# A residual add moves from VectorE into the out-projection's PSUM bank, and the pieces of each chunk are placed anew

**Profile.** One profiled execution on the slowest core, in us unless ns is written; L12 is line 12 of the kernel. 1 busy time (PEld: TensorE's weight loads), 2 busy tenths in 40 slices (PEclk: granted clock), 3 DMA queues, 4 the chain that ended last, 5 costly groups with the idle time before them and its releaser, 6 DMA issues. The chain is left out here.

```text
span 5300.1 us, 72259 instructions
## 1 busy us (share of the span) xinstructions
PE 4696.6 (89%) x24243; PEld 3862.7 (73%) x24243; DVE 4105.3 (77%) x4002; ACT 3424.4 (65%) x6963; POOL 3392.9 (64%) x3845
## 2 busy tenths in 40 slices
PE   7888888888888888888888888888689999999999
PEld 5777767676777777676767776767568888888887
DVE  5999999999999999999999999999942221212121
ACT  7887888888878888888788888887522222222222
POOL 6988998999889888998899899988610000000000
PEclk8999999999999999999999999999789999999999
DMA  2111111111111111111111111111221010101010
GB/s 94 49 53 51 62 57 53 53 56 53 53 51 60 59 53 52 56 52 53 52 57 61 54 51 54 55 53 49 74 76 48 24 48 24 48 25 48 24 48 16
DMA packets 139305, 272.40 MB, mean 51 GB/s; under 512 B 12561, under 2 KB 46225, under 8 KB 138546
## 3 DMA queue, kind: packets, MB, share of 16 engines
q1 hardware_dynamic: 138936, 267.77, 15.7%
HBM read 216.86 MB, written 50.86 MB: 51 GB/s over the span
## 5 line engine op out<-in xcount | busy, mean ns | idle before, releaser
L355 POOL TENSOR_TENSOR dbh<-du,b_rep 128x1020 f32<-128x1020 f32 x1024 | 2411.7, 2355 | 121.2 <-PE h_tok L537 111.9
L1192 DVE TENSOR_TENSOR_SCAN dbh<-da,dbh 128x1024 f32<-128x1024 f32 x1024 | 2324.2, 2272 | 6.2 <-ACT da L954 6.2
L954 ACT ACTIVATE da<-delta,neg_a 128x255 f32<-128x255 f32 x4096 | 1700.4, 463 | 580.2 <-DVE dbh L1192 579.0
L537 PE MATMUL h_tok<-ident,dbh 128*128 128x128 f32 x8192 | 1201.1, 286 | 475.1 <-DVE y_t L1203 404.4
L537 PEld LDWEIGHTS h_tok<-ident,dbh 128*128 128x128 f32 x8192 | 939.1, 145 | 784.3 <-DVE dbh L1192 608.0
L1203 DVE SCALAR_TENSOR_TENSOR y_t<-h_tok,c_tok,y_t 128x512 f32<-128x512 f32 x1920 | 1323.2, 727 | 10.3 <-PE h_tok L537 8.8
L500 PE MATMUL ring<-xn,w_big 128*128 128x256 f32 x4096 | 1051.0, 397 | 31.4 <-ACT zs L902 26.8
L1556 DVE SCALAR_TENSOR_TENSOR g_lo<-g,wf,g_hi 128x512 fp32r<-128x512 f32 x256 | 192.3, 751 | 1070.2 <-ACT g_hi L1518 1070.2
L500 PEld LDWEIGHTS ring<-xn,w_big 128*128 128x128 f32 x4096 | 770.6, 199 | 152.2 <-ACT zs L902 34.3
L1514 ACT ACTIVATE g<-h_ps,early 128x512 f32<-128x512 f32 x256 | 176.1, 688 | 1014.9 <-PE h_ps L1462 1014.9
L319 POOL TENSOR_TENSOR cv<-cv,taps 128x512 f32<-128x512 f32 x384 | 489.1, 1274 | 41.5 <-ACT taps L884 26.5
(11 more groups left out here) (119 smaller groups left out, 4696.3 us busy)
## 6 DMA issues: line engine op xcount, KB each, us to landing
b_rep<-b_scr SPq DMA_DIRECT2D x512, 256.0 KB, 3.2
x_t<-in_x SPq DMA_DIRECT2D x32, 512.0 KB, 4.6
x<-in_x SPq DMA_DIRECT2D x32, 512.0 KB, 4.6
x_scr<-x SPq DMA_DIRECT2D x32, 512.0 KB, 4.3
tn_scr<-d SPq DMA_DIRECT2D x32, 512.0 KB, 3.7
tn<-tn_scr SPq DMA_DIRECT2D x32, 512.0 KB, 6.4
x2t<-x_scr SPq DMA_DIRECT2D x32, 512.0 KB, 5.4
out<-x2t SPq DMA_DIRECT2D x16, 1024.0 KB, 5.1
```

What stands on the lines that cost most here:

```text
L355: pool.tensor_tensor(slot[:, :, 1:T], du[:, half, :, 1:T], rep, ALU.mult)
L537: mm = pe.transpose(h_tok[:, ts, d * P:d * P + P], dbh[:, unit % HS, d, ts * P:ts * P + P], ident[:, :])
L954: last = act.activation(da[:, unit % DS, d, 1:T], delta[:, k % 2, HT * half + d, 1:T], ACT.Exp, scale=neg_a[:, HT * half + d, n:n + 1])
L1192: dve.tensor_tensor_scan(h, da[:, unit % DS].rearrange("p a t -> p (a t)"), h, 0.0, ALU.mult, ALU.add).then_inc(h_ready, 1)
```

**Old kernel.**

| | before |
|---|---|
| median of 3 runs | 5303.12 us (5300.42 to 5303.28) |
| profiled execution | 5301.86 us, span 5300.1 us |
| PE busy | 4696.6 us (89%) |
| DVE busy | 4105.3 us (77%) |
| ACT busy | 3424.4 us (65%) |
| POOL busy | 3392.9 us (64%) |
| mean granted TensorE clock | 0.965 of full speed |

**Reference program.**

```python
# x: (2, 512, 64, 64) f32, read as 2 images of 4096 tokens with 512 channels
xn  = layernorm over channels (twice: _ln_c, then ln_w / ln_b)
xin, z = split(xn @ in_proj_w.T)                 # 1024 inner channels each
xs  = silu(causal 4-tap depthwise conv(xin) + conv_b)
dt, Bm, Cm = split(xs @ x_proj_w.T)              # 32, 16, 16
delta = softplus(dt @ dt_proj_w.T + dt_proj_b)
h   = exp(delta * A) * h + (delta * xs) * Bm     # recurrence over tokens, 16 states a channel
y   = sum over states of h * Cm, + xs * D_skip
out = (y * silu(z)) @ out_proj_w.T
x   = x + out                                    # the residual of this study
t   = tokens(x);  x = t + experts(layernorm(t))  # 6 experts mixed by one router vector per image
```

**Modification.** TensorE opens each 128x256 half of an out-projection bank with a matmul of the identity and x (`x2`), and the eight matmuls of the projection add to it. ScalarE copies the bank over `x2` (`take_x2`) and frees it; VectorE's `residual` is gone. TensorE now waits for the load of x. Many pieces of all four engines move by one or a few units. The core of the diff:

```diff
@@ tensor: out_tile
                 pe.wait_ge(*was_read(c, TB_GROUP[part]))
+                if part == 0:
+                    pe.wait_ge(xres_in, (c + 1) * 16)
+                    pe.matmul(dst[:, (m % 2) * T:(m % 2) * T + T], ident[:, :], x2[:, m, :], start=True, stop=False)
                 for d in (2 * part, 2 * part + 1):
                     mm = pe.matmul(dst[:, (m % 2) * T:(m % 2) * T + T], w_out[:, d, m * P:m * P + P],
-                                   zs[:, c % 2, d, :], start=d == 0, stop=d == DT - 1)
+                                   zs[:, c % 2, d, :], start=False, stop=d == DT - 1)
...
@@ scalar
+            def take_x2(c, i):
+                j = (OUT01, OUT23)[i]
+                act.wait_ge(ring_mm, made(c, j))
+                act.activation(x2[:, 2 * i:2 * i + 2, :].rearrange("p a t -> p (a t)"), ring[:, bank(c, j), :],
+                               ACT.Copy).then_inc(was_read(c, j)[0], 1)
...
@@ vector
-            def residual(c, i):
-                j = (OUT01, OUT23)[i]
-                dve.wait_ge(xres_in, (c + 1) * 16)
-                dve.wait_ge(ring_mm, made(c, j))
-                xr = x2[:, 2 * i:2 * i + 2, :].rearrange("p a t -> p (a t)")
-                dve.tensor_tensor(xr, xr, ring[:, bank(c, j), :], ALU.add).then_inc(bank_read[bank(c, j)], 1)
...
@@ vector: where its pieces stand
-                    elif unit == 11:
-                        if finish:
-                            residual(k - 1, 0)
-                    elif unit == 16:
-                        if finish:
-                            residual(k - 1, 1)
...
-                elif unit == 25:
+                    elif unit == 24:
                         if scans:
                             gate(k, 0)
```

More of the change, by code:

```diff
@@ L379, in _ @@
                 inject(0, unit)
-                if unit == 6:
+                if unit == 2:
+                    keep_tail(1)
+                elif unit == 6:
                     make_du(0, 1)
-                elif unit == 8:
+                elif unit == 10:
                     add_tap(1, 0, 0)
+                    add_tap(1, 0, 1)
                 elif unit == 11:
-                    add_tap(1, 0, 1)
-                elif unit == 12:
                     add_tap(1, 0, 2)
@@ L389, in _ @@
                     add_tap(1, 1, 0)
-                elif unit == 14:
                     add_tap(1, 1, 1)
+                    make_carry(0, 1)
                 elif unit == 15:
-                    make_carry(0, 1)
                     add_tap(1, 1, 2)
+                elif unit == 16:
+                    add_tap(1, 2, 0)
+                elif unit == 17:
+                    add_tap(1, 2, 1)
                 elif unit == 18:
-                    add_tap(1, 2, 0)
+                    add_tap(1, 2, 2)
                 elif unit == 19:
-                    add_tap(1, 2, 1)
-                    add_tap(1, 2, 2)
                     add_tap(1, 3, 0)
@@ L403, in _ @@
                     add_tap(1, 3, 2)
-                    keep_tail(2)
                 elif unit == 26:
                     make_du(1, 0)
-                elif unit == 27:
+                elif unit == 28:
                     first_decay(1, 0)
-                elif unit == 30:
+                elif unit == 31:
                     make_carry(1, 0)
@@ L416, in _ @@
                         inject(k, unit)
-                    if unit == 1:
+                    if unit == 2:
+                        if prepare:
+                            keep_tail(k + 1)
                         if scans and not first_of_image(k):
@@ L422, in _ @@
                             make_du(k, 1)
-                    elif unit == 8:
+                    elif unit == 10:
                         if prepare:
                             add_tap(k + 1, 0, 0)
+                            add_tap(k + 1, 0, 1)
                     elif unit == 11:
-                        if prepare:
-                            add_tap(k + 1, 0, 1)
-                    elif unit == 12:
                         if prepare:
@@ L434, in _ @@
                             add_tap(k + 1, 1, 0)
-                    elif unit == 14:
-                        if prepare:
                             add_tap(k + 1, 1, 1)
-                    elif unit == 15:
                         if scans:
                             make_carry(k, 1)
+                    elif unit == 15:
                         if prepare:
                             add_tap(k + 1, 1, 2)
-                    elif unit == 18:
+                    elif unit == 16:
                         if prepare:
                             add_tap(k + 1, 2, 0)
+                    elif unit == 17:
+                        if prepare:
+                            add_tap(k + 1, 2, 1)
+                    elif unit == 18:
                         if late:
                             sum_tokens(k - 2)
+                        if prepare:
+                            add_tap(k + 1, 2, 2)
                     elif unit == 19:
                         if prepare:
-                            add_tap(k + 1, 2, 1)
-                            add_tap(k + 1, 2, 2)
                             add_tap(k + 1, 3, 0)
@@ L620, in _ @@
                     in_tile(1, 1, 0)
-                elif unit == 3:
                     in_tile(1, 1, 1)
@@ L629, in _ @@
                     in_tile(1, 3, 1)
-                elif unit == 8:
+                elif unit == 9:
                     in_tile(1, 4, 0)
-                elif unit == 9:
                     in_tile(1, 4, 1)
+                    in_tile(1, 5, 0)
                 elif unit == 10:
-                    in_tile(1, 5, 0)
                     in_tile(1, 5, 1)
@@ L641, in _ @@
                     in_tile(1, 7, 0)
+                elif unit == 13:
                     in_tile(1, 7, 1)
-                elif unit == 15:
+                elif unit == 16:
                     in_tile(1, 8, 0)
-                elif unit == 16:
                     in_tile(1, 8, 1)
+                elif unit == 17:
                     in_tile(1, 9, 0)
-                elif unit == 17:
                     in_tile(1, 9, 1)
+                elif unit == 18:
                     token_mean(2, MEAN1, x_t)
-                elif unit == 18:
                     in_tile(1, 10, 0)
+                elif unit == 19:
                     in_tile(1, 10, 1)
                     in_tile(1, 11, 0)
-                elif unit == 19:
-                    in_tile(1, 11, 1)
                 elif unit == 20:
                     x_proj(1, 0)
+                    in_tile(1, 11, 1)
+                elif unit == 21:
                     x_proj(1, 1)
@@ L661, in _ @@
                     dt_pair(1, 0)
+                elif unit == 23:
                     dt_pair(1, 1)
-                elif unit == 23:
                     turn_back(0, 0)
@@ L666, in _ @@
                     turn_c(1)
+                    in_tile(1, 12, 0)
                 elif unit == 25:
-                    in_tile(1, 12, 0)
-                elif unit == 26:
                     in_tile(1, 12, 1)
                     in_tile(1, 13, 0)
+                    in_tile(1, 13, 1)
                 elif unit == 27:
-                    in_tile(1, 13, 1)
                     token_mean(2, VAR1, sq)
@@ L680, in _ @@
                     in_tile(1, 14, 0)
+                elif unit == 30:
                     in_tile(1, 14, 1)
-                elif unit == 30:
                     in_tile(1, 15, 0)
@@ L698, in _ @@
                             in_tile(k + 1, 1, 0)
+                            in_tile(k + 1, 1, 1)
                     elif unit == 3:
-                        if prepare:
-                            in_tile(k + 1, 1, 1)
-                    elif unit == 4:
                         if finish:
                             turn_back(k - 1, 3)
+                    elif unit == 4:
                         if prepare:
@@ L711, in _ @@
                     elif unit == 6:
+                        if finish:
+                            out_tile(k - 1, 0, 0)
+                            out_tile(k - 1, 0, 1)
                         if prepare:
@@ L724, in _ @@
                             out_tile(k - 1, 1, 1)
+                            out_tile(k - 1, 1, 2)
+                    elif unit == 9:
                         if prepare:
                             in_tile(k + 1, 4, 0)
-                        if finish:
-                            out_tile(k - 1, 1, 2)
-                    elif unit == 9:
+                            in_tile(k + 1, 4, 1)
                         if finish:
@@ L747, in _ @@
                             in_tile(k + 1, 7, 0)
+                        if finish:
+                            out_tile(k - 1, 2, 1)
+                    elif unit == 13:
+                        if prepare:
                             in_tile(k + 1, 7, 1)
-                    elif unit == 13:
                         if finish:
@@ L760, in _ @@
```

(114 more changed lines are left out.)

26 lines of the change are left out of this document (6 added, 20 removed).

**After the run.** Faster: a run takes 0.53% less time than it did.

The change takes 5276.01 us (median of 5, 5268.59 to 5277.31) against 5303.12 us (5300.05 to 5305.28) before, a ratio of 0.9947, 95% interval 0.9932 to 0.9961. It saves 27.1 us. The profiled execution took 5268.59 us with a span of 5266.8 us; it is the fastest of the five.

The account below looks back on a forecast made before the run. The prediction took VectorE's queue to bound the mixer: 5303.1 us less 37.2 us of residual adds plus 2 us of waiting at the first gate gave 5268 us, with a range of 5260 to 5284 us.

Parts of the forecast that it names:

- 37.2 us for 62 adds: Mixer, VectorE's queue: 62 of the 64 residual adds stand among scans, each worth 0.60 us, 37.2 us saved.
- 2 us of new waits: First gate, one unit earlier: 0 to 0.25 us of waiting a chunk, 0 to 8 us in all, taken as 2.
- The stage is bound by VectorE: Mixer: VectorE, busy 455.28 of 456 us, sets the pace; work leaving its queue shortens the stage if other engines keep feeding it.
- Free microseconds of the other engines: Each chunk: ScalarE's added 1.2 us and TensorE's 1.5 us fit in some 22 and 16 us free; none reaches the end.
- The placing: First gate moves about 3.6 us earlier with 1.9 us to spare; the later second delta matmul gives back nearly the missing 1.7.
- The way to a slower kernel that was named: Decays delayed at two places, 1.2 us each a chunk; VectorE loses 2.4, gains 1.2: 5340 us; chance of over 0.2% slower 0.03.

**Why the prediction was right, and where its reasoning was not.**

- **The forecast.** 5268 us with 5260 to 5284 us was predicted: 37.2 us for 62 adds of 0.60 us that leave VectorE, less 2 us of new waits. 5276.0 us was measured. The direction and the range held. That the time fell into the range is in part luck: the new placing, which the sum held only as a small cost, decided whether the 37.2 us counted at all, and its other gains and losses (20 us won by GpSimd's new places, 19 us lost by the rest) nearly cancel.
- **The stage is bound by VectorE.** Right for the kernel before (455.28 of 456 us busy), and not enough. With the residual moved to TensorE and ScalarE and every other piece in its old place, the kernel took 5303.8 us, ratio 0.9999 (0.9990 to 1.0009) to the kernel before: VectorE lost 37.2 us of adds and waited 42.2 us instead of 7.6. A queue that is busy all the time hides how little its suppliers have to spare.
- **Free microseconds of the other engines.** This is the step that failed. The prediction set 1.2 us of bank copies on ScalarE and 1.5 us of identity matmuls on TensorE against some 22 and 16 us a chunk that the two have free, and concluded that none of it reaches the end. These are averages over a chunk (taken as 114 us; it lasts 118). What counted was the order inside TensorE's queue at units 22 and 23, with the granted clock there, and GpSimd's crowding at units 19 and 20; the prediction's sum held GpSimd's slack nowhere. The identity matmuls were also sized too small: the trace has 39.4 us over about 16 chunks, 2.5 us a chunk. What they cost by themselves was not measured.
- **The placing.** It was priced only as a possible cost of 0 to 0.25 us a chunk at the first gate, VectorE's first multiplication by silu(z), now one unit earlier. That gate did not wait in the steady chunks; in the chunk that was read its transposes ended 0.15 us before it. But the moved pieces decided whether the gain arrived, one of TensorE's above all, and the prediction had seen this piece only as help for the gate.
- **The main cause.** Two things together: VectorE has 62 adds of 0.60 us fewer, and TensorE's second delta matmul (`dt_pair(k+1, 1)`) no longer stands ahead of the state transposes. Neither has the gain alone. With the adds put back into the changed kernel it took 5308.2 us, 32.2 us more; with the adds gone and every place old, 5303.8 us; with the adds gone and this single piece moved from unit 22 to 23, 5277.4 us. In its old place the piece waits up to 1.18 us for VectorE to read a PSUM bank, and in many chunks the granted clock falls (without the adds 0.57 on average over the 3 us in which the transposes run, in 30 chunks; 1.00 in the new place), the transposes behind it take up to 1.97 us instead of 1.09, and VectorE's adding into y waits. The fallen clock goes with all of these waits: the kernel before had the 1.18 us wait in all 30 chunks, but VectorE waited for transposes only in the 18 where the clock had fallen (7.6 us), and with the adds gone it had fallen in 29 of 30 (24.2 us). What makes it fall more often without the adds is open, and the full change with only this piece put back was not tried.
- **The size.** Of 37.2 us, 27.1 arrived; the prediction allowed 2 us of new waits. The traced run of the change shows 2.1 us more waits than before, 6.3 us of its 9.7 for the transposes of the chunk's last unit, behind ScalarE's square and softplus; with the square put back from unit 31 to 25 those 6.3 fell to 2.3. That run, at 5268.6 us, is 7.4 us faster than the median, and no trace shows what the slower ones wait for.
- **The way to a slower kernel that was named.** The prediction's way to 5340 us was ScalarE waiting for GpSimd, and freeing the ring banks late, so that VectorE's decays come late. ScalarE did wait for GpSimd's decays of the first column (58.4 us in 30 waits), but the list has no wait of VectorE for a decay in the scan stretch, so this cost does not show.
- **What the change left behind.** With the adds gone, that one TensorE piece and GpSimd's program in their new places, and every other piece in its old one, the kernel took 5257.0 us. The new places of ScalarE and VectorE and TensorE's other ones together therefore cost the full change some 19 us; which of them does was not tried, apart from the square.

On TensorE's clock at that place the Trainium skill bears, page "TensorE: Matmul & The Clock Gate", section "Part 1: The HAM clock gate": "the default state is throttled, and activity releases the throttle." The traces agree in part: with the piece in its new place, where it waits 0.16 us at most, the clock stayed full in all 30 chunks, and with the 1.18 us wait it fell in 18 of 30 in the kernel before. But in the other 12 it stayed full behind the same wait. And in its page "Perfetto Trace Analysis", section "Per-instruction lifecycle", the Trainium skill says that TensorE reorders only in a limited way (it can pull weight loads ahead of matmuls in flight) and that ScalarE, VectorE and GpSimd do not reorder at all. The trace agrees for matmuls: transposes with their states ready waited behind the blocked delta matmul.

**What to carry to other kernels.**

Before work is taken off an engine that is always busy, look at each supplier's queue for the piece that waits on a bank or a semaphore ahead of work that is ready; such a wait costs little while the busy engine hides it, and can take the whole gain once it doesn't. Test a moved computation and a new placing apart and then add the placing piece by piece: here, added in this order, one piece was worth 26 us, one engine's places another 20, and the rest cost 19. A chunk's average slack is no price for a place in a queue.

**What the runs showed that was not expected.**

- A 1.18 us wait of TensorE can be paid again behind it. With the adds gone, the granted clock in the window 2 to 5 us after `centre2` starts (VectorE's centring for the second norm, the read that the piece waits for) averaged 0.57 with the piece in its old place and 1.00 in its new one, and a group of eight transposes took up to 1.97 against 1.09 us. In the kernel before, the same wait was followed by a fallen clock in 18 of 30 chunks only, and VectorE waited in no other.
- GpSimd's reserve for the convolution taps was less than the 1.2 us a chunk that VectorE's adds took: without the adds VectorE waited for it 29 times in 30 chunks, 12.0 us in all.
- The runs of the change spread over 9 us (5268.2 to 5277.3 over both sets), and the profiled one was the fastest both times, while the kernel with only the adds gone and that TensorE piece and GpSimd's program moved spread over 3 us (4 runs).
